# Last heads of an output projection tile by tile, experts' splits beside them, and the experts' loop turned by one step

## The chip, the cores and the metric

The kernel runs on one core of one Trainium2 chip. The metric is the device time of one execution in microseconds, as the median of several runs; less is better.

## What is computed

The kernel is one decoder layer on 896 tokens (16 sequences of 56, width 512): a self attention, a cross attention with 32 heads of 128 over 1556 keys, and a mixture of 64 experts of rank 16. The change touches only what follows the cross attention:

```python
x = x + cross_attention_heads @ Wo            # 32 heads, each 128 x 512
xn = layernorm(x)
scores = xn @ Wr.T                            # 64 experts
top_vals, top_idx = top_k(scores, 16)
G = scatter(softmax(top_vals))                # gates, 0 elsewhere
h = einsum('nd,krd->nkr', xn, A)              # 64 experts x rank 16 = 1024 columns
out = einsum('nkr,kdr->nd', h * G[:, :, None], B) * 2.0
x = x + out
```

## The kernel before

Stages run one after the other, each in a block of its own with one program for each engine: TensorE (PE), VectorE (DVE), ScalarE (ACT), GpSimd (POOL) and SyncE (SP, which issues the transfers). Nothing is planned by a tool: each engine runs its instructions in the order written, and semaphores hold them where one needs another's work. The stage of this case is the last, `output_and_experts`.

Every matrix product is made of three (`mm3`, L83 to L88): each fp32 operand is split into a high part, rounded by ACT, and a low part, the difference, and PE multiplies high by high, high by low and low by high. So each operand costs a copy on ACT and a subtraction on POOL or DVE before PE may use it.

*Output projection.* The 896 tokens are seven tiles of 128 (`NTT`), and each tile has a bank of PSUM of its own, so that all seven accumulate over the 32 heads. One head is 21 matmuls: 7 tiles by 3 products. The heads go in pairs through two sets of buffers (`k` = 0 and 1). SP loads the head's weights and outputs (L1338 to L1352), ACT makes the high parts (L1406, L1407), POOL the weights' low part (L1387), DVE the outputs' low part (L1445). ACT starts the split of head n when PE has ended head n-2 (`head_ok`, which two no-ops put ahead by two at the start). Seven matmuls of zeros open the accumulations before the first head (L1534) and seven close them after the last (L1544); the semaphore `acc_ok` follows the last of these. Between the heads' loads SP places five other transfers (`parts`): the experts' first weights `er` in two, the second weights `eb` in two, and the residual `x1`, each after three pairs of heads.

*Between.* After its last head ACT makes the high parts of `er` (L1410, four) and `eb` (L1412, eight), and POOL their low parts (L1390, L1393). DVE adds the residual to the seven banks (L1449), and then waits for the last of POOL's low parts (`e_lo`) before it does anything else. SP loads tile 0 of the sum into `xt` by a transfer when all seven are added.

*Experts.* For each tile: `normalize` (DVE with two small steps on POOL, from `xt`), `turn_tokens` (PE transposes, 4), `tokens` (ACT high part, DVE low part of the transposed tokens), `router_and_h` (PE: 12 matmuls of 64 columns, then 24 of 512), `route` (DVE with ACT: the 16 largest scores and their gates), `gated` (DVE, two), `turn_gated` (PE transposes, 8), `back` (ACT) and `gated_low` (DVE), `experts_out` (PE, 24 matmuls of 512 columns), `result` (DVE), and the store. The loop's order is

```python
            with pe.Fori(0, NTT - 1) as i:
                turn_tokens(i + 1)
                turn_gated(i)
                experts_out(i)
                router_and_h(i + 1)
            with dve.Fori(0, NTT - 1) as i:
                normalize(i + 1)
                gated(i)
                gated_low(i)
                tokens(i + 1)
                result(i)
                route(i + 1)
```

## Time and profile before

| | |
|---|---|
| time, median of 3 runs | 3062.43 us (3061.52 to 3068.78) |
| the profiled execution's own time | 3066.52 us |
| its span in the trace | 3064.7 us |
| the last stage in it | 2769.5 us to the end, 295 us |
| its heads, from the first matmul to the last | 2776.7 to 2931.4 us |
| its experts, from the first product to the last | 2949.9 to 3060.8 us |

Times in the trace are microseconds from the start of the span, and all rows quoted are from the one profiled execution. A busy share says how long an engine had an instruction in work, and not whether anybody waited for it; the rows of the timeline say that. TensorE's clock is granted at one of two levels, 2.4 GHz (1.00 in the column PEclk) and 1.2 GHz (0.50); a value between is a stretch that has both.

### The profile page before, as it was taken

How to read it: one execution, taken by the hardware profiler on the slowest of the kernel's cores; microseconds unless marked ns; L12 is line 12 of the kernel's file. 1: busy time of each engine (PE TensorE's matmuls, PEld its weight loads, DVE VectorE, ACT ScalarE, POOL GpSimd, SP SyncE). 2: the span in 40 equal slices, each digit the busy share in tenths (PEclk: the TensorE clock that was granted, in tenths of full speed). 3: DMA queues.
4: the chain of work that ended last, by engine and by line, in shares of the span. 5: the costliest groups of instructions: out<-in, count | busy, mean ns of one | idle time of the engine just before them, and what ended most of it. 6: DMA issues, size and time to landing. Idle time of an engine off the chain costs nothing. (4 is left out here: it accounts for less than half of the span.)

```text
span 3064.7 us, 53262 instructions
## 1 busy us (share of the span) xinstructions
PE 2892.5 (94%) x17066; PEld 2640.4 (86%) x17066; DVE 2160.0 (70%) x2651; ACT 1735.7 (57%) x2709; POOL 1579.0 (52%) x1163
## 2 busy tenths in 40 slices
PE   7996988999999999999999999999999999988978
PEld 6775978999999998999999999999899999976866
DVE  4552235888878888888788888888888878882334
ACT  2332334766666666666676666666666666662321
POOL 0002222657564667666575757466766656562230
PEclk9997999999999999999999999999999999998989
DMA  1015641112120212111111212021211111104521
GB/s 60 29 31 195 240 177 48 40 50 61 22 61 21 61 24 68 40 41 40 42 40 51 57 25 61 21 61 29 64 40 42 40 42 40 26 10 155 188 74 41
DMA packets 279316, 188.21 MB, mean 61 GB/s; under 512 B 217516, under 2 KB 248732, under 8 KB 277932
## 3 DMA queue, kind: packets, MB, share of 16 engines
q1 hardware_dynamic: 264096, 149.43, 17.6%
q10 hardware_dynamic: 14172, 32.51, 2.9%
q8 instruction: 145, 2.38, 0.3%
q0 software_dynamic: 816, 3.19, 0.3%
q14 instruction: 87, 0.71, 0.1%
HBM read 130.57 MB, written 50.86 MB: 59 GB/s over the span
## 5 line engine op out<-in xcount | busy, mean ns | idle before, releaser
L893 POOL TENSOR_TENSOR ca_keysum<-ca_keysum,ca_weights 128x448 f32<-128x448 f32 (+1 forms) x704 | 1120.6, 1592 | 59.7
L1070 DVE TENSOR_TENSOR ca_weights_lo<-ca_weights,ca_weights_hi 128x896 fp32r<-128x896 f32 x384 | 581.8, 1525 | 56.5 <-ACT ca_weights_hi L950 56.0
L932 ACT ACTIVATE ca_weights<-ca_bank 128x448 f32<-128x448 f32 (+1 forms) x832 | 443.8, 542 | 251.1 <-PE ca_bank L88 239.6
L1038 DVE TENSOR_TENSOR ca_keymax<-ca_bank,ca_keymax 128x448 f32<-128x448 f32 (+1 forms) x704 | 437.6, 622 | 72.7 <-ACT ca_weights L932 50.1
L1049 DVE TENSOR_TENSOR ca_weights<-ca_weights,ca_max_wide 128x1792 f32<-128x1792 f32 (+1 forms) x256 | 419.2, 1659 | 77.5 <-PE ca_max_wide L1217 77.5
L86 PE MATMUL ca_bank<-split_w_hi,split_ctx_hi 128*128 128x256 f32 x1536 | 443.0, 288 | 5.2 <-DVE ca_keymax L1038 3.8
L88 PE MATMUL ca_bank<-split_w_hi,split_ctx_lo 128*128 128x256 f32 x1536 | 431.1, 281 | 0.0
L87 PE MATMUL ca_bank<-split_w_lo,split_ctx_hi 128*128 128x256 f32 x1536 | 430.1, 280 | 0.0
L950 ACT ACTIVATE ca_weights_hi<-ca_weights 128x896 fp32r<-128x896 f32 x384 | 364.5, 949 | 104.5 <-PE ca_out L88 88.7
L890 POOL TENSOR_TENSOR ca_keysum<-ca_weights 128x448 f32<-128x448 f32 x64 | 74.3, 1161 | 615.6 <-ACT ca_weights L938 615.6
L86 PE MATMUL ca_bank<-split_ctx_hi,split_w_hi 128*128 128x384 f32 (+1 forms) x1024 | 356.0, 348 | 9.3 <-DMA ca_ident<-ident 9.3
L938 ACT ACTIVATE ca_weights<-ca_weights 128x1792 f32<-128x1792 f32 (+1 forms) x256 | 354.3, 1411 | 4.6 <-DVE ca_weights L1049 4.5
L88 PE MATMUL ca_bank<-split_ctx_hi,split_w_lo 128*128 128x384 f32 (+1 forms) x1024 | 348.7, 341 | 0.0
L87 PE MATMUL ca_bank<-split_ctx_lo,split_w_hi 128*128 128x384 f32 (+1 forms) x1024 | 347.9, 340 | 0.0
L86 PE MATMUL ca_bank<-ca_q_hi,ca_k_hi 128*128 128x448 f32 (+1 forms) x832 | 309.8, 372 | 35.4 <-DVE ca_v_lo L1029 31.9
L881 POOL TENSOR_TENSOR split_ctx_lo<-split_ctx_raw,split_ctx_hi 128x384 fp32r<-128x384 f32 (+1 forms) x240 | 239.8, 1031 | 190.3 <-ACT split_ctx_hi L916 190.2
L88 PE MATMUL ca_bank<-ca_q_hi,ca_k_lo 128*128 128x448 f32 (+1 forms) x832 | 308.4, 371 | 0.0
L87 PE MATMUL ca_bank<-ca_q_lo,ca_k_hi 128*128 128x448 f32 (+1 forms) x832 | 308.0, 370 | 0.0
L86 PEld LDWEIGHTS ca_bank<-split_w_hi,split_ctx_hi 128*128 128x128 f32 x1536 | 288.9, 188 | 20.0 <-DVE ca_keymax L1038 20.0
L86 PE MATMUL ca_out<-ca_weights_hi,ca_v_hi 128*128 128x448 f32 x768 | 286.4, 373 | 17.1 <-issue 9.9
L87 PEld LDWEIGHTS ca_bank<-split_w_lo,split_ctx_hi 128*128 128x128 f32 x1536 | 290.0, 189 | 0.0
L88 PEld LDWEIGHTS ca_bank<-split_w_hi,split_ctx_lo 128*128 128x128 f32 x1536 | 288.9, 188 | 0.0
(183 smaller groups left out, 5589.4 us busy)
## 6 DMA issues: line engine op xcount, KB each, us to landing
split_ctx_raw<-ctx SPq DMA_DIRECT2D x45, 768.0 KB, 5.8
q<-qp_q_stage_hi ACTq DMA_DIRECT2D x32, 448.0 KB, 2.5
q<-qp_q_stage_lo ACTq DMA_DIRECT2D x32, 448.0 KB, 2.6
ca_q_hi<-q SPq DMA_DIRECT2D x64, 224.0 KB, 3.4
ca_q_lo<-q SPq DMA_DIRECT2D x64, 224.0 KB, 3.7
oT<-ca_out_stage SPq DMA_DIRECT2D x64, 224.0 KB, 2.8
oe_o_raw<-oT SPq DMA_DIRECT2D x32, 448.0 KB, 3.4
split_ctx_raw<-ctx SPq DMA_DIRECT2D x15, 696.0 KB, 4.6
```

The lines of the kernel that those rows point to most:

```text
L86: nc.tensor.matmul(out, a[0], b[0], start=start, stop=False)
L87: nc.tensor.matmul(out, a[0], b[1], start=False, stop=False)
L88: return nc.tensor.matmul(out, a[1], b[0], start=False, stop=stop)
L881: nc.gpsimd.tensor_tensor(clo[:, c, s], craw[:, g % 2, c, 0:GW[g]], chi[:, c, s].bitcast(F32), ALU.subtract).then_inc(c_lo, 1)
L890: nc.gpsimd.tensor_tensor(su[:], pr[:, 0], pr[:, 1], ALU.add).then_inc(sum_ok, 1)
L893: nc.gpsimd.tensor_tensor(su[0:w], su[0:w], pr[0:w, c], ALU.add).then_inc(sum_ok, 1)
L932: nc.scalar.activation(pr[0:w, c], bank[0:w, c % NBANK, 0:NQ], ACT.Copy).then_inc(s_out, 1)
L938: nc.scalar.activation(pr[0:w, c0:c1], pr[0:w, c0:c1], ACT.Exp).then_inc(exp_ok, 1)
L950: nc.scalar.activation(pth[:, pair_slots(p)], pr[:, c:c + 2], ACT.Copy).then_inc(hi_ok, 1)
L1038: nc.vector.tensor_tensor(mx[0:w], bank[0:w, c % NBANK, 0:NQ], pr[0:w, 0] if c == 1 else mx[0:w], ALU.max).then_inc(max_ok, 1)
L1049: nc.vector.tensor_tensor(pr[0:w, c0:c1], pr[0:w, c0:c1], wide[0:w, 0:NQ].unsqueeze(1).broadcast_to([w, c1 - c0, NQ]), ALU.subtract).then_ ...
L1070: nc.vector.tensor_tensor(ptl[:, s], pr[:, c:c + 2], pth[:, s].bitcast(F32), ALU.subtract).then_inc(lo_ok, 1)
```

## The change

Four things change, all in `output_and_experts`:

- The 14 matmuls of zeros are gone. The first head's first product opens each accumulation, and the last head's last product closes it.
- Heads 0 to 29 run as before. Heads 30 and 31 run tile by tile: for each tile the six matmuls of both heads (`last_heads`), each tile with a signal of its own, after a wait for both heads' splits. The transposes of tile 0 (`turn_tokens(0)`) stand ahead of the seventh tile's. DVE adds the residual to each tile as it is signalled, and takes the statistics of tiles 0 and 1 straight from the sum, with no transfer.
- The splits of `er` and `eb` stand beside the last twelve heads: ACT does one after each of heads 20 to 27, DVE (not POOL any more) the low parts of `er` after heads 21 to 24, POOL those of `eb`, in pairs of two, after heads 25 to 28. SP's five other transfers come after two pairs of heads each, and not three.
- The experts' loop is turned: PE does `turn_gated(i)`, `router_and_h(i + 1)`, `turn_tokens(i + 2)`, `experts_out(i)`, and DVE `gated_low(i)`, `normalize(i + 2)`, `route(i + 1)`, `gated(i + 1)`, `tokens(i + 2)`, `result(i)`. The loop has one turn fewer, and the last two tiles are written out.

```diff
--- before.py
+++ after.py
@@ -1279,8 +1279,9 @@
+        NP = H2 // 2
+        LOOP = NP - 6
         idn = m.sb("ident", [P, P])
-        zero = m.sb("zero", [P, D], F32R)
...
@@ -1342,55 +1343,60 @@
             parts = [(er[:, 0:2], w_er[:, 0:2], e_in), (er[:, 2:4], w_er[:, 2:4], e_in),
                      (eb[:, 0:4], w_eb[:, 0:4], e_in), (eb[:, 4:8], w_eb[:, 4:8], e_in),
                      (x2[:], x1.rearrange("(n p) d -> p n d", p=P), x_in)]
+            def heads(i):
+                for k in range(2):
+                    sp.wait_ge(w_lo, i * 2 + k + 1)
+                    sp.wait_ge(o_lo, i * 2 + k + 1)
+                    sp.dma_start(wr[:, k], w_o[i * 2 + (k + 2)]).then_inc(w_in[k], 16)
+                    sp.dma_start(orw[:, k], oT_dram[:, i * 2 + (k + 2)]).then_inc(w_in[k], 16)
+
             for n, (dst, src, arrived) in enumerate(parts):
...
+                with sp.Fori(2 * n, 2 * n + 2) as i:
+                    heads(i)
                 sp.dma_start(dst, src).then_inc(arrived, 16)
-            sp.wait_ge(x2_ok, NTT)
+            with sp.Fori(2 * len(parts), NP - 1) as i:
+                heads(i)
+            sp.wait_ge(x2_ok, 3)
             sp.nop().then_inc(load_go, 1)
-            sp.dma_start(xt[:], x2[:, 0]).then_inc(t_in, 16)
-            sp.wait_ge(xn_ok, 1)
-            sp.nop().then_inc(load_go, 1)
-            sp.dma_start(xt[:], x2[:, 1]).then_inc(t_in, 16)
+            sp.dma_start(xt[:], x2[:, 2]).then_inc(t_in, 16)
 
             def tile(i, more):
                 sp.wait_ge(res_ok, i + 1)
                 sp.nop().then_inc(load_go, 1)
                 sp.dma_start(xres[:], x2[:, i]).then_inc(res_in, 16)
                 if more:
-                    sp.wait_ge(xn_ok, i + 2)
+                    sp.wait_ge(xn_ok, i + 3)
                     sp.nop().then_inc(load_go, 1)
-                    sp.dma_start(xt[:], x2[:, i + 2]).then_inc(t_in, 16)
+                    sp.dma_start(xt[:], x2[:, i + 3]).then_inc(t_in, 16)
                 sp.wait_ge(res_ok, i + 2)
                 sp.nop().then_inc(load_go, 1)
                 sp.dma_start(out_rows[bass.ds(i * P, P)], res[:]).then_inc(stored, 16)
 
-            with sp.Fori(0, NTT - 2) as i:
+            with sp.Fori(0, NTT - 3) as i:
                 tile(i, True)
-            for t in range(NTT - 2, NTT):
+            for t in range(NTT - 3, NTT):
                 tile(t, False)
             sp.wait_ge(stored, 16 * (NTT + 1))
 
         @block.gpsimd
         def _(pool):
-            nc.gpsimd.memset(zero[:].bitcast(F32), 0.0).then_inc(zero_ok, 1)
             nc.gpsimd.memset(neghalf[:], -0.5)
             nc.gpsimd.memset(eps[:], EPS)
-            with pool.Fori(0, H2 // 2) as i:
+
+            def low_head(i, k):
+                pool.wait_ge(w_hi, i * 4 + (2 * k + 1))
+                nc.gpsimd.tensor_tensor(wl[:, k], wr[:, k], wh[:, k].bitcast(F32), ALU.subtract).then_inc(w_lo, 1)
+
+            with pool.Fori(0, LOOP) as i:
                 for k in range(2):
-                    pool.wait_ge(w_hi, i * 4 + (2 * k + 1))
-                    nc.gpsimd.tensor_tensor(wl[:, k], wr[:, k], wh[:, k].bitcast(F32), ALU.subtract).then_inc(w_lo, 1)
-            for c in range(DC):
-                pool.wait_ge(e_hi, c + 1)
-                nc.gpsimd.tensor_tensor(erl[:, c], er[:, c], erh[:, c].bitcast(F32), ALU.subtract).then_inc(e_lo, 1)
-            for c in range(KC):
-                pool.wait_ge(e_hi, DC + c + 1)
-                nc.gpsimd.tensor_tensor(ebl[:, c], eb[:, c], ebh[:, c].bitcast(F32), ALU.subtract).then_inc(e_lo, 1)
+                    low_head(i, k)
+            for n in range(2 * (NP - LOOP)):
+                low_head(LOOP + n // 2, n % 2)
+                if n in (5, 6, 7, 8):
+                    c = 2 * (n - 5)
+                    pool.wait_ge(eb_hi, n - 4)
+                    nc.gpsimd.tensor_tensor(ebl[:, c:c + 2], eb[:, c:c + 2], ebh[:, c:c + 2].bitcast(F32),
+                                            ALU.subtract).then_inc(eb_lo, 1)
...
@@ -1399,17 +1405,23 @@
 
         @block.scalar
         def _(act):
-            with act.Fori(0, H2 // 2) as i:
+            def head(i, k):
+                act.wait_ge(w_in[k], i * 32 + 32)
+                act.wait_ge(head_ok, i * 2 + k + 1)
+                nc.scalar.activation(wh[:, k], wr[:, k], ACT.Copy).then_inc(w_hi, 1)
+                nc.scalar.activation(oh[:, k], orw[:, k], ACT.Copy).then_inc(w_hi, 1)
+
+            with act.Fori(0, LOOP) as i:
                 for k in range(2):
-                    act.wait_ge(w_in[k], i * 32 + 32)
-                    act.wait_ge(head_ok, i * 2 + k + 1)
-                    nc.scalar.activation(wh[:, k], wr[:, k], ACT.Copy).then_inc(w_hi, 1)
-                    nc.scalar.activation(oh[:, k], orw[:, k], ACT.Copy).then_inc(w_hi, 1)
+                    head(i, k)
             act.wait_ge(e_in, 16 * 5)
-            for c in range(DC):
-                nc.scalar.activation(erh[:, c], er[:, c], ACT.Copy).then_inc(e_hi, 1)
-            for c in range(KC):
-                nc.scalar.activation(ebh[:, c], eb[:, c], ACT.Copy).then_inc(e_hi, 1)
+            for n in range(2 * (NP - LOOP)):
+                head(LOOP + n // 2, n % 2)
+                if n < DC:
+                    nc.scalar.activation(erh[:, n], er[:, n], ACT.Copy).then_inc(er_hi, 1)
+                elif n < DC + KC // 2:
+                    c = 2 * (n - DC)
+                    nc.scalar.activation(ebh[:, c:c + 2], eb[:, c:c + 2], ACT.Copy).then_inc(eb_hi, 1)
 
...
@@ -1428,35 +1440,56 @@
...
+            def tile(i, following, after):
+                back(i)
+                if following:
+                    front(i + 1)
+                if after:
+                    tokens(i + 2)
+
             tokens(0)
             front(0)
-            with act.Fori(0, NTT - 1) as i:
-                back(i)
-                tokens(i + 1)
-                front(i + 1)
-            back(NTT - 1)
+            tokens(1)
+            with act.Fori(0, NTT - 2) as i:
+                tile(i, True, True)
+            tile(NTT - 2, True, False)
+            tile(NTT - 1, False, False)
 
         @block.vector
         def _(dve):
             dve.nop().then_inc(res_ok, 1)
-            with dve.Fori(0, H2 // 2) as i:
+            def low_head(i, k):
+                dve.wait_ge(w_hi, i * 4 + (2 * k + 2))
+                nc.vector.tensor_tensor(ol[:, k], orw[:, k], oh[:, k].bitcast(F32), ALU.subtract).then_inc(o_lo, 1)
+
+            with dve.Fori(0, LOOP) as i:
                 for k in range(2):
-                    dve.wait_ge(w_hi, i * 4 + (2 * k + 2))
-                    nc.vector.tensor_tensor(ol[:, k], orw[:, k], oh[:, k].bitcast(F32), ALU.subtract).then_inc(o_lo, 1)
+                    low_head(i, k)
+            for n in range(2 * (NP - LOOP)):
+                low_head(LOOP + n // 2, n % 2)
+                if n in (1, 2, 3, 4):
+                    dve.wait_ge(er_hi, n)
+                    nc.vector.tensor_tensor(erl[:, n - 1], er[:, n - 1], erh[:, n - 1].bitcast(F32), ALU.subtract).then_inc(er_lo, 1)
             dve.wait_ge(x_in, 16)
-            dve.wait_ge(acc_ok, 1)
-            for t in range(NTT):
+
+            def residual(t):
+                dve.wait_ge(acc_ok, t + 1)
                 nc.vector.tensor_tensor(x2[:, t], ps[:, t], x2[:, t], ALU.add).then_inc(x2_ok, 1)
-            dve.wait_ge(e_lo, DC + KC)
-
-            def normalize(i):
-                dve.wait_ge(t_in, i * 16 + 16)
-                nc.vector.bn_stats(stat[:], xt[:]).then_inc(stats, 1)
+
+            def statistics(i, tile):
+                nc.vector.bn_stats(stat[:], tile).then_inc(stats, 1)
                 dve.wait_ge(stats, i + 1)
                 dve.nop().then_inc(passed, 1)
                 nc.vector.bn_aggr(mv[:], stat[:]).then_inc(meanvar, 1)
+
+            def scaled(i, tile):
                 dve.wait_ge(rstd_ok, i + 1)
-                nc.vector.tensor_scalar(xn[:], xt[:], mv[:, 0:1], rstd[:, 0:1], ALU.subtract, ALU.mult).then_inc(xn_ok, 1)
+                nc.vector.tensor_scalar(xn[:], tile, mv[:, 0:1], rstd[:, 0:1], ALU.subtract, ALU.mult).then_inc(xn_ok, 1)
+
+            def normalize(i):
+                dve.wait_ge(t_in, i * 16 - 16)
+                statistics(i, xt[:])
+                scaled(i, xt[:])
 
...
+            def tile(i, following, after):
+                gated_low(i)
+                if after:
+                    normalize(i + 2)
+                if following:
+                    route(i + 1)
+                    gated(i + 1)
+                if after:
+                    tokens(i + 2)
+                result(i)
+
+            residual(0)
+            dve.wait_ge(x2_ok, 1)
+            statistics(0, x2[:, 0])
+            residual(1)
+            scaled(0, x2[:, 0])
+            for t in range(2, NTT - 1):
+                residual(t)
             tokens(0)
+            residual(NTT - 1)
+            statistics(1, x2[:, 1])
+            scaled(1, x2[:, 1])
             route(0)
-            with dve.Fori(0, NTT - 1) as i:
-                normalize(i + 1)
-                gated(i)
-                gated_low(i)
-                tokens(i + 1)
-                result(i)
-                route(i + 1)
-            gated(NTT - 1)
-            gated_low(NTT - 1)
-            result(NTT - 1)
+            gated(0)
+            tokens(1)
+            with dve.Fori(0, NTT - 2) as i:
+                tile(i, True, True)
+            tile(NTT - 2, True, False)
+            tile(NTT - 1, False, False)
 
         @block.tensor
         def _(pe):
             for _ in range(2):
                 pe.nop().then_inc(head_ok, 1)
             pe.nop().then_inc(stored, 16)
-            pe.wait_ge(zero_ok, 1)
-
-            for t in range(NTT):
-                nc.tensor.matmul(ps[:, t], zero[:, 0:P], zero[:], start=True, stop=False)
-            with pe.Fori(0, H2 // 2) as i:
+
+            def head(i, k, first):
+                pe.wait_ge(w_lo, i * 2 + k + 1)
+                pe.wait_ge(o_lo, i * 2 + k + 1)
+                for t in range(NTT):
+                    s = slice(t * P, (t + 1) * P)
+                    last = mm3(nc, ps[:, t], (oh[:, k, s], ol[:, k, s]), (wh[:, k], wl[:, k]), first, False)
+                last.then_inc(head_ok, 1)
+
+            def last_heads(t):
+                s = slice(t * P, (t + 1) * P)
                 for k in range(2):
-                    pe.wait_ge(w_lo, i * 2 + k + 1)
-                    pe.wait_ge(o_lo, i * 2 + k + 1)
-                    for t in range(NTT):
-                        s = slice(t * P, (t + 1) * P)
-                        last = mm3(nc, ps[:, t], (oh[:, k, s], ol[:, k, s]), (wh[:, k], wl[:, k]), False, False)
-                    last.then_inc(head_ok, 1)
-            for t in range(NTT):
-                last = nc.tensor.matmul(ps[:, t], zero[:, 0:P], zero[:], start=False, stop=True)
-            last.then_inc(acc_ok, 1)
-            pe.wait_ge(e_in, 16 * 5)
-            pe.wait_ge(x2_ok, NTT)
-            pe.wait_ge(e_lo, DC + KC)
+                    last = mm3(nc, ps[:, t], (oh[:, k, s], ol[:, k, s]), (wh[:, k], wl[:, k]), False, k == 1)
+                last.then_inc(acc_ok, 1)
 
...
+            def tile(i, following, after):
+                turn_gated(i)
+                if following:
+                    router_and_h(i + 1)
+                if after:
+                    turn_tokens(i + 2)
+                experts_out(i)
+
+            head(0, 0, True)
+            head(0, 1, False)
+            with pe.Fori(1, NP - 1) as i:
+                for k in range(2):
+                    head(i, k, False)
+            pe.wait_ge(w_lo, H2)
+            pe.wait_ge(o_lo, H2)
+            for t in range(NTT - 1):
+                last_heads(t)
             turn_tokens(0)
+            last_heads(NTT - 1)
+            pe.wait_ge(x2_ok, NTT)
+            pe.wait_ge(er_lo, DC)
+            pe.wait_ge(eb_lo, KC // 2)
             router_and_h(0)
-            with pe.Fori(0, NTT - 1) as i:
-                turn_tokens(i + 1)
-                turn_gated(i)
-                experts_out(i)
-                router_and_h(i + 1)
-            turn_gated(NTT - 1)
-            experts_out(NTT - 1)
+            turn_tokens(1)
+            with pe.Fori(0, NTT - 2) as i:
+                tile(i, True, True)
+            tile(NTT - 2, True, False)
+            tile(NTT - 1, False, False)
```

## Rows read from the trace of the kernel before

**Rows 1.** Busy time of each engine in seven stretches, with granted clock.

```profile
core 0: us, PE busy (x) PEld busy (x) DVE busy (x) ACT busy (x) POOL busy (x), PEclk, DMA share, GB/s
2577.30:2579.30 2.00, 0.01 (x1) 0.00 (x0) 2.00 (x4) 1.66 (x3) 2.00 (x2) 1.00 0.03 3
2580.00:2583.40 3.40, 3.40 (x11) 2.98 (x11) 3.00 (x3) 1.09 (x2) 3.32 (x2) 0.52 1.10 303
2776.70:2781.40 4.70, 4.70 (x11) 3.73 (x12) 1.43 (x1) 0.84 (x2) 1.28 (x1) 0.50 0.71 212
2922.00:2931.40 9.40, 9.40 (x44) 7.76 (x43) 1.45 (x1) 9.33 (x14) 8.07 (x4) 1.00 0.33 125
2935.00:2949.90 14.90, 1.10 (x5) 0.73 (x5) 4.65 (x9) 0.60 (x1) 10.43 (x10) 0.51 0.13 49
2949.90:2955.50 5.60, 5.60 (x19) 5.02 (x20) 1.96 (x12) 0.57 (x2) 0.00 (x0) 0.50 0.03 10
3010.00:3040.00 30.00, 28.13 (x141) 22.23 (x139) 13.01 (x41) 3.90 (x9) 1.49 (x4) 1.00 0.12 44
```

**Rows 2.** The chain that ended last, from the heads on: start, duration, what.

```profile
2934.90 9.78 POOL oe_eb_lo L1393 x8
...
2944.70 0.70 DVE oe_stat L1454
...
2949.89 0.42 PE oe_ps L86
...
3060.53 0.24 PE oe_ps L88
```

**Rows 3.** Timeline at the last two heads: start, duration, engine, what, idle before.

```profile
2921.87 0.39 PE L86 MATMUL oe_ps<-oe_wo_hi,oe_o_hi 128*128 128x512 f32 x1
...
2922.07 0.63 ACT L1406 ACTIVATE oe_wo_hi<-oe_wo_raw 128x512 fp32r<-128x512 f32 x1 [3.28 <-PE oe_ps L88]
...
2922.78 1.30 POOL L1387 TENSOR_TENSOR oe_wo_lo<-oe_wo_raw,oe_wo_hi 128x512 fp32r<-128x512 f32 x1 [3.46 <-ACT oe_wo_hi L1406]
...
2923.58 1.45 DVE L1445 TENSOR_TENSOR oe_o_lo<-oe_o_raw,oe_o_hi 128x896 fp32r<-128x896 f32 x1 [3.31 <-ACT oe_o_hi L1407]
...
2931.39 1.75 PE L1544 MATMUL oe_ps<-oe_zero 128*128 128x512 f32 x7
...
2933.26 1.29 DVE L1449 TENSOR_TENSOR oe_x<-oe_ps,oe_x 128x512 f32<-128x512 f32 x2 [8.23 <-PE oe_ps L1544]
```

**Rows 4.** Timeline of one turn of the experts' loop.

```profile
2959.53 0.60 PE L1553 MATMUL oe_ps<-oe_ident,oe_xn 128*128 128x128 f32 x4
...
2959.96 1.17 PE L1572 MATMUL oe_ps<-oe_ident,oe_gated 128*128 128x128 f32 x8
...
2961.97 0.50 PE L86 MATMUL oe_ps<-oe_eb_hi,oe_gatedT_hi 128*128 128x512 f32 x1 [0.85 <-DVE oe_gatedT_lo L1502]
...
2967.70 0.19 PE L86 MATMUL oe_ps<-oe_er_hi,oe_xnT_hi 128*128 128x64 f32 x1
...
2969.53 0.23 DVE L1470 MAX8 oe_top<-oe_router 128x8 f32<-128x64 f32 x1 [0.76 <-ACT oe_router L1417]
...
2974.30 0.40 PE L88 MATMUL oe_ps<-oe_er_hi,oe_xnT_lo 128*128 128x512 f32 x1
...
2974.84 1.28 DVE L1496 TENSOR_TENSOR oe_gated<-oe_ps,oe_gate 128x512 f32<-128x512 f32 x2
...
2974.98 0.66 PE L1553 MATMUL oe_ps<-oe_ident,oe_xn 128*128 128x128 f32 x4 [0.28 <-DVE oe_xn L1459]
...
2977.65 0.50 PE L86 MATMUL oe_ps<-oe_eb_hi,oe_gatedT_hi 128*128 128x512 f32 x1 [0.81 <-DVE oe_gatedT_lo L1502]
```

**Rows 5.** Groups of instructions of the last stage: busy, mean ns, idle before.

```profile
L1445 DVE TENSOR_TENSOR oe_o_lo<-oe_o_raw,oe_o_hi 128x896 fp32r<-128x896 f32 x32 | 46.3, 1447 | 113.6 <-ACT oe_o_hi L1407 113.6
...
L1410 ACT ACTIVATE oe_er_hi<-oe_er_raw 128x1088 fp32r<-128x1088 f32 x4 | 4.1, 1098 | 0.0
```

**Rows 6.** Transfers: KB each, median us from issue to landing.

```profile
oe_o_raw<-oT SPq DMA_DIRECT2D x32, 448.0 KB, 3.4
...
oe_x<-x SPq DMA_DIRECT2D x1, 1792.0 KB, 9.8
```

More of the change, by code:

```diff
@@ L1320, in output_and_experts @@
         w_hi, w_lo, o_lo, head_ok, acc_ok = (m.sem(n) for n in ("wo_hi", "wo_lo", "o_lo", "head", "accumulated"))
-        zero_ok, load_go, res_in = m.sem("zeros_set"), m.sem("load_issued"), m.sem("residual_in")
-        e_hi, e_lo = m.sem("experts_hi"), m.sem("experts_lo")
+        load_go, res_in = m.sem("load_issued"), m.sem("residual_in")
+        er_hi, er_lo, eb_hi, eb_lo = (m.sem(n) for n in ("er_hi", "er_lo", "eb_hi", "eb_lo"))
         t_in, stats, passed, meanvar, vareps, rstd_ok, xn_ok = (m.sem(n) for n in (
@@ L1344, in _ @@
                      (x2[:], x1.rearrange("(n p) d -> p n d", p=P), x_in)]
-            per = (H2 // 2 - 1) // len(parts)
-            for n, (dst, src, arrived) in enumerate(parts):
-                with sp.Fori(n * per, (n + 1) * per) as i:
-                    for k in range(2):
-                        sp.wait_ge(w_lo, i * 2 + k + 1)
-                        sp.wait_ge(o_lo, i * 2 + k + 1)
-                        sp.dma_start(wr[:, k], w_o[i * 2 + (k + 2)]).then_inc(w_in[k], 16)
-                        sp.dma_start(orw[:, k], oT_dram[:, i * 2 + (k + 2)]).then_inc(w_in[k], 16)
+            def heads(i):
[4 more added lines that the diff above has]
+                    sp.dma_start(orw[:, k], oT_dram[:, i * 2 + (k + 2)]).then_inc(w_in[k], 16)
+            for n, (dst, src, arrived) in enumerate(parts):
+                with sp.Fori(2 * n, 2 * n + 2) as i:
+                    heads(i)
                 sp.dma_start(dst, src).then_inc(arrived, 16)
-            sp.wait_ge(x2_ok, NTT)
+            with sp.Fori(2 * len(parts), NP - 1) as i:
+                heads(i)
+            sp.wait_ge(x2_ok, 3)
             sp.nop().then_inc(load_go, 1)
-            sp.dma_start(xt[:], x2[:, 0]).then_inc(t_in, 16)
-            sp.wait_ge(xn_ok, 1)
-            sp.nop().then_inc(load_go, 1)
-            sp.dma_start(xt[:], x2[:, 1]).then_inc(t_in, 16)
+            sp.dma_start(xt[:], x2[:, 2]).then_inc(t_in, 16)
             def tile(i, more):
@@ L1510, in result @@
                 nc.vector.tensor_tensor(res[:], ps[:, 6], xres[:], ALU.add).then_inc(res_ok, 1)
-            normalize(0)
+            def tile(i, following, after):
[15 more added lines that the diff above has]
+                residual(t)
             tokens(0)
+            residual(NTT - 1)
+            statistics(1, x2[:, 1])
+            scaled(1, x2[:, 1])
             route(0)
-            with dve.Fori(0, NTT - 1) as i:
-                normalize(i + 1)
-                gated(i)
-                gated_low(i)
-                tokens(i + 1)
-                result(i)
-                route(i + 1)
-            gated(NTT - 1)
-            gated_low(NTT - 1)
-            result(NTT - 1)
+            gated(0)
[4 more added lines that the diff above has]
+            tile(NTT - 1, False, False)
         @block.tensor
```

## The prediction, made before the changed kernel ran

> **What bounds the kernel now.** I read the table of busy time by stretches first, then the chain that ended last, then the timeline at the two places where that table shows TensorE (PE) not full. While the heads run, PE is never idle and its clock is at 2.4 GHz: 9.40 of 9.40 us. Between the last head and the experts it works 1.10 of 14.9 us. In the experts' loop it is busy 28.13 of 30 us, also at 2.4 GHz, with DVE at 13.01 and ACT at 3.90 [rows 1]. So PE sets the time but for one hole and a few small waits in each turn. The chain names what fills the hole: POOL's eight low parts of `eb`, 9.78 us, and then DVE's statistics of tile 0 at 2944.70, which had nothing else to wait for [rows 2].
>
> The sum needs two segments of PE's time: from the end of head 29, which is where head 30 begins, 2921.87, to the first product of the experts, 2949.89; and from there to the end of the last product, 3060.53 + 0.24 = 3060.77 [rows 2, 3]. They are 28.0 and 110.9 us.
>
> **The first segment after the change.** ACT starts the split of head 31 when head 29 is done, as before: 2922.07. DVE's low part ends at 2923.58 + 1.45 = 2925.03 [rows 3]. Before, PE worked on head 30 meanwhile. Now head 30 waits for both splits, because each tile takes both heads. So PE stands for 2925.1 - 2921.9 = 3.3 us: a wait that the change adds. Queued behind it are only PE's own products; ACT and POOL have nothing to do for PE's end at that place, as the experts' splits are over by then.
>
> Then come the same 42 products, 2931.39 - 2921.87 = 9.5 us, and four transposes between, 2959.96 - 2959.53 = 0.43 us [rows 3, 4]. DVE adds tile t while PE works on t+1: a tile is 9.52/7 = 1.36 us for PE, and two additions take 1.29 us [rows 3], so DVE keeps up, and the statistics of tile 0 (in the loop some 2 us with POOL's steps, part of the 5.3 us below) fit before the sixth tile ends. Only the seventh addition is bare: the last product's pass, the addition of 0.65 us and the hand-over, together 0.9 us. I set 3.3 + 9.5 + 0.4 + 0.9 = 14.1 us.
>
> The clock is the third term. A wait of 2 us of PE, 2577.3 to 2579.3, was followed by a stretch from 2580.0 to 2583.4 with the clock at 0.52 [rows 1]. The new wait is longer. Such a stretch costs half of its length, 1.7 us; after the long holes the clock came back 4.7 and 5.6 us into the work [rows 1], which would cost 2.4 and 2.8. The new wait lies nearest to the 2 us one; I take 1.5 us, as a part of the stretch may fall on the wait itself, with 0 and 2.8 as ends. After: 14.1 + 1.5 = 15.6 us; gain 28.0 - 15.6 = 12.4 us. The seven closing products of zeros, 1.75 us [rows 3], are inside this.
>
> **The splits that move.** They lay on the chain; now they lie beside heads, and each engine must stay inside a head's 9.52/2 = 4.76 us. ACT: 0.63 + 0.94 + 1.10 = 2.7 us. DVE: 1.45 us and a part of `er` 1088 wide, by the rate of the 896 wide one 1.447 x 1088/896 = 1.76, together 3.2 us. POOL: 1.30 us and two of `eb`, 9.78/8 x 2 = 2.45, together 3.75 us [rows 2, 3, 5]. A split is needed 4.76 us after ACT starts it and is ready after 2925.03 - 2922.07 = 3.0, so there are 1.6 us to spare, besides. Price: nothing. If that cover were gone, POOL, the fullest, would add what it runs over 4.76 in four heads. The transfers come after four heads each, not six. A head's load goes out some 3.2 us after the split begins and is wanted 2 x 4.76 after the split began, so it has 6.3 us for its 3.4. The load of `x1`, 9.8 us, used to be last; now a head's load is issued 4.76 us behind it. Queued wholly behind it, that load lands 9.8 - 4.76 + 3.4 = 8.4 us after its issue, 2.1 late, of which 1.6 are spare [rows 6]. I take 0.2 us, between 0 and 2.1.
>
> **The zeros at the start.** The first head began at 2776.7 because its split came then, so the seven opening products were hidden. They did run PE before it; the clock rose 4.7 us into the heads. After the long hole with only 1.1 us of work in it, it rose 5.6 us into the work [rows 1]. So their loss costs at most (5.6 - 4.7)/2 = 0.5 us; I take 0.2. By the Trainium skill (TensorE: Matmul & The Clock Gate, Part 1: The HAM clock gate), idleness throttles the array and only work releases it; by it the opening zeros were a help and the new wait is a harm. The rows agree for the harm, 1.2 GHz behind a 2 us wait, and both are in the sum by the rows.
>
> **The loop.** One turn lasts 2977.65 - 2961.97 = 15.7 us. PE's own work in it: `experts_out` 2967.70 - 2961.97 = 5.7, `router_and_h` from 2967.70 to the end of the last product's own pass, 9.52/42 = 0.23 after 2974.30, 6.8, and twelve transposes at 0.43 for four, 1.3: 13.8 us. The other 1.9 are PE's waits, first for DVE's `xn` and `gated`, and then for the low part of the transposed gates (0.28 and 0.81 by the idle column, the rest within the transposes' busy time) [rows 4]. Turned, every one of these has a stretch of products between producer and user. I walk DVE from the start of `turn_gated(i)`: result of the tile before to 1.1, low gates 1.3 to 2.6; then `normalize` and `route`, which with their waits took 2974.84 - 2969.53 = 5.3 us, to about 8; `gated` 1.3 to 9.3; `tokens` to 10. PE wants the low gates at about 0.9 + 6.8 + 0.4 = 8.1, the normalized tile at 7.7, `gated` at 13.8. The closest is the normalized tile: low gates 2.6 and 2.5 of normalizing, 5.1 against 7.7. So a turn is 13.8 us.
>
> Five turns and the ends, from the first product: `router_and_h(0)` 6.8, transposes 0.4, a wait for the second gated half and for tile 1's tokens, about 1.6 with the transposes in it, then 6.8 + 0.4 + 5.7: 21.8 us. Four full turns: 55.2. The turn without `turn_tokens`: 13.4. The last tile: transposes, splits and products, as 2961.97 - 2959.96 = 2.0, less the second tile's share, 1.9, and 5.7: 7.6. Together 98.0 and 0.2 for the last pass, against 110.9. Gain 12.7 us; of the 110.9, about 2.8 were the low clock after the hole.
>
> **Sum.** 12.4 + 12.7 - 0.2 - 0.2 = 24.7 us off the span of 3064.7: 3040.0. The profiled execution's own time is 1.8 us above its span, and 4.1 us above the median of the runs, 3062.43; off that median the forecast is 3037.7, rounded to 3038. 0.3%, about 9 us, is what a measurement of this kernel can tell from none.
>
> **Rivals.**
> *The turned loop does not run at PE's pace* (7%): the turn stays near 15.7 us. For it: the programs are longer, and PE's branch back now stands where no wait covers it. Against: the heads' loop branches back too, and two heads take 9.52 us for 42 products, with nothing over [rows 3]. Then only the first segment and the vanished low clock stand, 12.4 + 2.8 - 0.4 = 14.8: 3048. Beside it, the Trainium skill (Runtime: NRT & Kernel Launch, Instruction fetch mechanics) warns that a taken branch can force a fetch that stalls; by that rule, in a loop with five turns, the time would come out here, between 3038 and 3048.
>
> *The heads starve* (6%): an engine with splits beside the heads, or the transfers of x1 and the experts among them, runs over. Four heads by 2.5 us, one POOL part each: 10 us, 3048. Against: 1.0 us of room on POOL, and 1.6 in the split [rows 3, 5].
>
> *The clock stays low through the short products and waits up to the first turn* (5%): the new wait and the waits of 0.9 and 1.6 us follow one another; 1.2 GHz over the 9.5 and the first 20 us would double some 25 us of products in place of 3: about 11 us, 3049.
>
> *Slower than before* (2%): the clock is at 1.2 GHz through much of the loop. PE then needs 27.6 for 13.8 us of products. The gain of 25 is gone when 50 us of the new 98 are at that clock; the whole loop would give 3038 + 90 = 3128. For it: the stretches at 1.2 GHz each side of this stage. Against: the old loop, with more waits, kept 1.00 [rows 1].
>
> **Chances.** The forecast as summed holds 80%, the rest as above. Its bounds: all unknown costs at their best, 1.5 + 0.4 less, 3036, and some 2 us of the runs' own spread, 3034; all at their worst, 1.3 + 1.9 + 0.3 more, 3042. The range reaches to 3047, towards the cases at 3048. Faster by over 0.3% are the forecast and most of three rivals, which all lie at 3048 or 3049 before 3053: 0.93. Within 0.3%, where two of them run together: 0.05. Slower: 0.02.
>
> **What would show it.** PE waits once for some 3.3 us ahead of head 30, and 1.2 GHz follows for about 3.4 us. No wait of PE ahead of heads 20 to 29, and one below 0.5 us behind the load of `x1`. Experts' first product about 14 to 16 us after head 29's end. Turns of 13.8 us with no idle of PE inside. If the turn is 14.5 or more, the walk of DVE or the branch was wrong; if heads 20 to 30 are not 4.76 us apart, the splits or transfers were.

## The result, and the profile after

The changed kernel takes 3041.6 us, the median of five runs from 3034.2 to 3045.3, beside 3065.6 of five for the kernel before (3061.5 to 3068.8): ratio 0.9921, 95% interval 0.9902 to 0.9940. That is 24.0 us less, where 24.7 were forecast, and that they lie so near is in part luck: the prediction started from a median of 3062.4, which two more runs of the kernel before moved up by 3.1, and off 3062.4 the changed kernel gains 20.8. The span of the profiled execution is 3043.1 us in place of 3064.7, 21.6 less; this is what the sum can be held against. Most of this text is on the 3 us between the sum and that span, and on how far traces of one kernel differ.

The stretches that answer to [rows 1], of the changed kernel: the wait ahead of head 30, the last heads behind it, the experts' start, and four turns of the loop.

```profile
core 0: us, PE busy (x) PEld busy (x) DVE busy (x) ACT busy (x) POOL busy (x), PEclk, DMA share, GB/s
2776.50:2780.90 4.40, 4.36 (x10) 3.47 (x11) 1.53 (x1) 0.41 (x1) 1.03 (x1) 0.50 0.70 186
2922.30:2925.40 3.10, 0.00 (x0) 0.00 (x0) 1.42 (x1) 1.47 (x2) 1.26 (x1) 0.81 0.00 0
2925.50:2931.10 5.60, 5.60 (x13) 4.38 (x14) 1.72 (x4) 0.00 (x0) 0.73 (x2) 0.50 0.00 0
2931.10:2939.10 8.00, 7.25 (x34) 5.65 (x32) 5.16 (x9) 0.60 (x1) 0.03 (x1) 1.00 0.18 67
2941.40:2944.80 3.40, 3.40 (x10) 2.62 (x9) 1.97 (x13) 0.35 (x1) 0.00 (x0) 0.51 0.00 0
...
2957.00:3012.00 55.00, 55.00 (x289) 46.16 (x287) 28.35 (x84) 9.03 (x20) 2.95 (x8) 1.00 0.14 53
```

In the loop PE is busy 55.00 of 55 us. The hole of 15 us is a wait of 3.1 and one below 1 us. But the clock was at 1.2 GHz for 5.6 us of work behind the wait, and once more for 3.4 us in the experts' first products.

The timeline of the same places, to be laid beside [rows 3]: the split of head 31, the wait, tile 0's transposes, the last tile's sum, the first expert product.

```profile
2922.38 0.63 ACT L1411 ACTIVATE oe_wo_hi<-oe_wo_raw 128x512 fp32r<-128x512 f32 x1 [3.28 <-PE oe_ps L88]
...
2923.88 1.42 DVE L1463 TENSOR_TENSOR oe_o_lo<-oe_o_raw,oe_o_hi 128x896 fp32r<-128x896 f32 x1 [3.31 <-ACT oe_o_hi L1412]
...
2925.45 0.77 PE L86 MATMUL oe_ps<-oe_wo_hi,oe_o_hi 128*128 128x512 f32 x1 [3.16 <-DVE oe_o_lo L1463]
...
2936.35 0.60 PE L1598 MATMUL oe_ps<-oe_ident,oe_xn 128*128 128x128 f32 x4
...
2938.39 0.69 DVE L1477 TENSOR_TENSOR oe_x<-oe_ps,oe_x 128x512 f32<-128x512 f32 x1
...
2939.13 0.30 PE L86 MATMUL oe_ps<-oe_er_hi,oe_xnT_hi 128*128 128x64 f32 x1 [0.78 <-DVE oe_x L1477]
```

One turn of the new loop, beside [rows 4]: from one `experts_out` to the next, 2970.79 - 2956.99 = 13.8 us, with no idle time noted at any of PE's rows.

```profile
2956.99 0.48 PE L86 MATMUL oe_ps<-oe_eb_hi,oe_gatedT_hi 128*128 128x512 f32 x1
...
2962.70 1.04 PE L1617 MATMUL oe_ps<-oe_ident,oe_gated 128*128 128x128 f32 x8
...
2963.49 0.28 PE L86 MATMUL oe_ps<-oe_er_hi,oe_xnT_hi 128*128 128x64 f32 x1
...
2970.43 0.60 PE L1598 MATMUL oe_ps<-oe_ident,oe_xn 128*128 128x128 f32 x4
...
2970.79 0.48 PE L86 MATMUL oe_ps<-oe_eb_hi,oe_gatedT_hi 128*128 128x512 f32 x1
```

### The profile page after: what moved, and what is told of

Its sections match the earlier page's. It is cut to its first block and busy times, and to the rows that moved or that the text cites. A ratio compares the mean times of both kernels' runs of the same rounds, so it can differ in the third digit from the quotient of the medians.

```text
span 3043.1 us, 53147 instructions
## 1 busy us (share of the span) xinstructions
PE 2884.8 (95%) x17052; PEld 2636.2 (87%) x17052; DVE 2167.4 (71%) x2655; ACT 1734.3 (57%) x2705; POOL 1570.7 (52%) x1154
```

## The experiments

All times below called *stage* are read from a trace, from the first product of head 0 to the end of the span: 288.1 us before, 266.5 in the first trace of the changed kernel. What lies ahead of the stage is the same in all kernels, yet head 0 begins anywhere between 2770.2 and 2779.6 us, as much as several of the changes are worth, and no run shows why. So the stage tells what the ratios can't, but each stage is one trace, and two traces differ by up to 1 us at the start alone: behind head 0's first product the clock stays at 1.2 GHz for 3.4 to 5.3 us, with the seven opening products of zeros (loop alone, first row: 3.4 us; before: 4.9) as without them (all at once, second row: 5.3 us).

```profile
2770.60:2774.00 3.40, 3.40 (x8) 2.71 (x9) 1.43 (x1) 0.56 (x1) 1.08 (x1) 0.51 0.58 211
2775.50:2780.80 5.30, 5.28 (x13) 4.15 (x14) 1.44 (x1) 0.78 (x1) 1.28 (x1) 0.50 0.75 239
```

| kernel | stage, us | first head to first expert product | rest of PE | ratio to before, interval |
|---|---|---|---|---|
| before | 288.1 | 173.2 | 110.9 | |
| changed, first trace | 266.5 | 162.6 | 100.0 | 0.9921 (0.9902 to 0.9940) |
| front alone | 272.2 | 159.7 | 108.5 | 0.9955 (0.9939 to 0.9972) |
| loop alone | 278.8 | 172.5 | 102.4 | 0.9963 (0.9950 to 0.9975) |
| wait filled | 262.4 | 160.1 | 98.4 | 0.9915 (0.9898 to 0.9931) |
| no wait | 259.8 | 156.0 | 99.9 | 0.9901 (0.9884 to 0.9917) |
| changed, again | 262.8 | 160.4 | 98.4 | 0.9928 (0.9907 to 0.9949) |
| warm start | 264.7 | 160.8 | 100.0 | 0.9941 (0.9921 to 0.9961) |
| all three | 256.1 | 153.8 | 98.4 | 0.9907 (0.9891 to 0.9923) |
| splits after | 280.0 | 174.2 | 101.9 | 0.9980 (0.9968 to 0.9992) |
| x1 last | 263.3 | 160.9 | 98.4 | 0.9929 (0.9909 to 0.9949) |
| no zeros, else before | 288.2 | 173.3 | 110.9 | 0.9999 (0.9984 to 1.0014) |
| all at once | 268.0 | 162.7 | 101.4 | 0.9949 (0.9932 to 0.9965) |
| changed, third | 267.2 | 163.2 | 100.0 | one run |

**The two halves.** Front alone is the changed kernel with the old order of the loop:

```diff
-            turn_tokens(1)
-            with pe.Fori(0, NTT - 2) as i:
-                tile(i, True, True)
-            ...
+            with pe.Fori(0, NTT - 1) as i:
+                turn_tokens(i + 1)
+                turn_gated(i)
+                experts_out(i)
+                router_and_h(i + 1)
```

and the like on DVE, ACT and SP. Loop alone is the kernel before with `tile` as above on all four.

> All of the change but the turned loop: zeros gone, last heads by tiles, splits beside the heads, statistics of tile 0 from the sum; the experts' loop in its old order. By the sum, the segment from head 29's end to the first expert product is what the changed kernel has, 17 us in place of 28, and the loop keeps turns of 15.7 us; the low clock at the loop's start shrinks from 5.6 us to about 3. Together about 12.5 us off the kernel before, ratio 0.996. If the gains of the two halves are not independent (the loop needs the early tiles of the front), this one gives less than 10 and the loop alone less than 9.

> The kernel before with only the experts' loop turned; the hole after the heads stays, with the low clock after it. By the sum: turns of 13.8 us in place of 15.7, about 10 us off, ratio 0.997, and 5.6 us at 1.2 GHz at the loop's start as before. The rival, that the branch back costs something where no wait covers it, gives turns above 14.5 and less than 6 us off.

The loop alone takes 9.3 us off the stage, with turns of 13.78 to 13.80 us; the branch back costs nothing that these turns show. The front alone takes off 15.9 us, with turns of 15.64: 3 us more than expected. Together 25.2, and the changed kernel took off 21.6. The reason is in the clock of the front alone, at its wait and in the 30 us behind it:

```profile
2917.50:2920.60 3.10, 0.00 (x1) 0.03 (x1) 1.42 (x1) 1.47 (x2) 1.26 (x1) 1.00 0.00 0
2920.60:2950.60 30.00, 28.37 (x140) 22.90 (x141) 15.16 (x40) 3.42 (x8) 1.50 (x4) 1.00 0.10 36
```

The same wait, 3.16 us, and the clock never left 2.4 GHz. In the changed kernel the same 30 us have 0.85 and 125 products:

```profile
2925.40:2955.40 30.00, 28.76 (x125) 23.34 (x126) 16.36 (x46) 3.34 (x8) 2.23 (x6) 0.85 0.07 27
```

**Is the low clock the wait's, or the program's?** Two kernels ran with the halves: one that fills the wait with products nobody reads (first cut below), one that has no wait (second cut).

```diff
+            pe.wait_ge(er_lo, DC)
+            for _ in range(13):
+                nc.tensor.matmul(ps[:, 7], erh[:, 0, 0:P], erh[:, 1, 0:BANK], start=True, stop=True)
             pe.wait_ge(w_lo, H2)
             pe.wait_ge(o_lo, H2)
```

> The changed kernel with 13 products into the eighth bank, which nobody reads, while PE waits for head 31's split. The wait stays as long, only PE is not idle in it. Theory: the 3.2 us of idleness bring the 6.8 us at 1.2 GHz behind it, which cost 2.8 us; filled, the clock stays at 2.4 GHz, products of the last heads pass at 0.23 us from the first on, and the span falls by 2.8 us, by 4.5 if the second low stretch, 3.4 us at 2941 to 2945, hangs on the same wait. Rival: the low stretch is owed to something else, such as the splits or the transfers, and nothing changes, or the 13 products add up to 0.5 us.

```diff
+            pe.wait_ge(w_lo, H2 - 1)
+            pe.wait_ge(o_lo, H2 - 1)
+            for t in range(5):
+                one_head(t, 0)
             pe.wait_ge(w_lo, H2)
             pe.wait_ge(o_lo, H2)
-            for t in range(NTT - 1):
+            for t in range(5):
+                one_head(t, 1).then_inc(acc_ok, 1)
+            for t in range(5, NTT - 1):
                 last_heads(t)
```

> The changed kernel, where head 30's products of the first five tiles run ahead of the wait for head 31's split, and head 31's of these tiles behind it. The wait of 3.2 us goes, and with it the low clock: 3.2 + 2.8 = 6.0 us, less about 0.5 for DVE, which then has five tiles' sums 0.68 us apart and ends the last one later. Expected 5 to 6 us off the changed kernel. If the low clock stays though no wait is left, only 2.5 us.

Filled, there is no low clock and the stage is 262.4 us, 4.1 less. Without the wait it is 259.8, 6.7 less, though a stretch of 3.4 us at 1.2 GHz still came, 1.3 us behind the wait of 1.1 us ahead of the first expert product. The 30 us from the last heads on, filled and without the wait:

```profile
2924.80:2954.80 30.00, 28.60 (x145) 23.64 (x146) 18.56 (x50) 3.94 (x9) 2.25 (x6) 1.00 0.07 27
2919.90:2949.90 30.00, 28.50 (x139) 23.32 (x138) 18.79 (x49) 5.42 (x11) 3.53 (x7) 0.94 0.07 27
```

Both fit the theory, and neither proves it, as the front alone had no low clock with its wait left in. The medians don't help: filled, 3041.0 us, which is the changed kernel's 3041.6 within the spread; without the wait, 3036.4. So the changed kernel ran again as it was.

> The changed kernel once more, unaltered, for its trace. In its first trace two stretches at 1.2 GHz, 6.8 and 3.4 us long, lay behind the wait of 3.2 us ahead of head 30; in the kernel with the front alone the same wait of 3.16 us had none behind it. Theory: whether and how long the clock falls behind a wait of this size differs from execution to execution, so that this trace shows another sum of low stretches between 2920 and 2950, between 0 and 10 us, with the stage shorter by half of the difference. Rival: the low clock belongs to this program (the turned loop behind the wait), and the same 6.8 and 3.4 us are back.

> The changed kernel a third time, for its trace: again the wait of 3.16 us ahead of head 30, and either no stretch at 1.2 GHz behind it (stage 262.8 us) or one of some us (up to 266.5).

The second trace, at the wait and behind it, and then the third:

```profile
2925.90:2929.00 3.10, 0.00 (x1) 0.03 (x1) 1.42 (x1) 1.47 (x2) 1.26 (x1) 1.00 0.00 0
2929.00:2959.00 30.00, 28.81 (x146) 23.75 (x147) 18.51 (x49) 3.95 (x9) 2.24 (x6) 1.00 0.07 27
```

```profile
2923.50:2926.60 3.10, 0.00 (x0) 0.00 (x0) 1.42 (x1) 1.47 (x2) 1.26 (x1) 0.87 0.00 0
2926.60:2956.60 30.00, 28.78 (x124) 23.34 (x125) 16.25 (x45) 3.34 (x8) 2.23 (x6) 0.84 0.07 27
```

One program, one wait to the hundredth, and 0 or some 4.6 us of cost. The second trace's stage of 262.8 us is also within 0.4 of the filled kernel's: what filling is worth, beyond a good draw, isn't shown. Seven traces in all have this wait of 3.16 to 3.17 us. The clock fell in both stretches in three (changed, first and third, and warm start: 6.8 and 3.4 us), once for 3.4 us in one (x1 last), and not at all in three (changed, again; front alone; splits after, this one judged only on the 8 us before its next hole). In all four of these traces where it fell, it fell first inside the wait, 2.0 to 2.8 us after PE had stopped. That ties the first fall to PE's idleness; whether 3 us of it bring one differs from execution to execution of one program, and what decides it no run here shows. The cause of the second stretch is open: it began 2.2 to 2.4 us after the wait of 0.78 us ahead of the router's products, only in the three traces that had the long first stretch, while four traces have that same 0.78 us and nothing behind it (changed, again; front alone; wait filled; x1 last).

**The start.** Eighteen products of zeros ahead of head 0, on a tile that POOL clears.

```diff
+            pe.wait_ge(warm_ok, 1)
+            for _ in range(18):
+                nc.tensor.matmul(ps[:, 7], warm[:, 0:P], warm[:], start=True, stop=True)
             head(0, 0, True)
```

> The changed kernel with 18 products of zeros into the eighth bank ahead of head 0, while PE waits for the first transfer (the kernel before had 7, of 3.4 us). At 1.2 GHz one takes 0.43 us. Theory: with PE busy from 2770 to the first head the clock rises before that head, which then runs at 2.4 GHz from its first product: 4.4 us at 1.2 GHz go, 2.2 us gained. Rival: products of zeros do not raise the clock, or they end late; then nothing or a loss of up to 1 us.

The trace agrees: the zeros run from 2767.7, the clock rises among them, and head 0 has 2.4 GHz from its first product, although PE stood for 1.7 us between.

```profile
2767.70:2775.50 7.80, 6.12 (x18) 4.60 (x18) 1.43 (x1) 2.47 (x4) 1.59 (x3) 0.76 0.57 193
2775.60:2780.00 4.40, 4.40 (x20) 3.63 (x21) 1.52 (x1) 0.37 (x1) 0.98 (x1) 1.00 0.67 212
```

The stage is 264.7 us beside the 266.5 and 267.2 of the two traces that drew the same low stretches: 1.8 to 2.5 us. It is also half of the 3.4 to 5.3 us at 1.2 GHz that the other traces have there. The ratio, 0.9941, doesn't show it; 2 us are less than it can tell.

**All three together**, with the first router product no longer behind the last tile's sum:

```diff
-            for t in range(2, NTT - 1):
+            for t in range(2, 5):
                 residual(t)
             tokens(0)
-            residual(NTT - 1)
+            for t in range(5, NTT):
+                residual(t)
```

and on PE `x2_ok` at 5 ahead of `router_and_h(0)`, at 7 behind it.

> The kernel without the wait, with the warm start, and with the first router products no longer held by the last tile's sum (DVE makes tile 0's tokens ahead of the last two additions). From the 259.8 us that the stage took without the wait: 2.2 off for the warm start, 0.7 for the additions, 1.7 for the low stretch of 3.4 us if it does not come. Expected 255 to 258 us for the stage, 9 to 11 off the changed kernel, ratio to the kernel before 0.9885.

The stage is 256.1 us, as expected, with no low clock from the first head on and 0.11 us between the last heads' product and the experts' first.

```profile
2770.20:2774.60 4.40, 4.40 (x19) 3.63 (x20) 1.44 (x1) 0.78 (x1) 1.29 (x1) 1.00 0.65 194
2914.00:2944.00 30.00, 29.48 (x150) 24.15 (x149) 19.57 (x50) 5.34 (x11) 3.53 (x7) 1.00 0.07 27
```

Its median is 3033.9 us, that of the changed kernel beside it 3042.6. The ratio to the kernel before is 0.9907, where 0.9885 was expected: that is outside the interval, so the runs gained less than was expected, though the stage did what it should. Its interval overlaps those of the kernel without the wait and of the changed kernel. So that it is the fastest rests on the traces: 3.7 us below the kernel without the wait, of which 1.6 are the other's low stretch.

**The splits.** ACT's and POOL's experts' splits go behind their last head again, and POOL takes back DVE's low parts of `er` as well, as in the kernel before. So this run undoes two things at once: the place of the splits, and DVE's share in them. The first lines of POOL's part of the edit:

```diff
             for n in range(2 * (NP - LOOP)):
                 low_head(LOOP + n // 2, n % 2)
-                if n in (5, 6, 7, 8):
-                    ...
+            for c in range(DC):
+                pool.wait_ge(er_hi, c + 1)
+                nc.gpsimd.tensor_tensor(erl[:, c], er[:, c], erh[:, c].bitcast(F32), ALU.subtract).then_inc(er_lo, 1)
```

> The changed kernel with the experts' splits where they were, after ACT's and POOL's last head, and POOL making both low parts. POOL starts at about 2925 and needs 10.3 us for er and 9.8 for eb, so that the first expert product comes at about 2945.5 in place of 2939.1, and PE stands for 7 us and more ahead of it, with the low clock behind: 6 to 9 us slower than the changed kernel. If the move of the splits is worth nothing because the sums hold the experts anyway, less than 2 us.

It is 13.5 us slower in the stage than the first trace, 17.2 than the second: far more than expected. The timeline shows what I had left out:

```profile
2924.74 10.26 POOL L1397 TENSOR_TENSOR oe_er_lo<-oe_er_raw,oe_er_hi 128x1088 fp32r<-128x1088 f32 x4 [0.57 <-ACT oe_er_hi L1424]
...
2934.95 9.24 POOL L1400 TENSOR_TENSOR oe_eb_lo<-oe_eb_raw,oe_eb_hi 128x1024 fp32r<-128x1024 f32 x4
...
2945.02 0.55 DVE L1487 TENSOR_SCALAR oe_xn<-oe_x,oe_meanvar,oe_rstd 128x512 f32<-128x512 f32 x1 [15.68 <-POOL oe_rstd L1406]
...
2945.62 1.11 PE L1598 MATMUL oe_ps<-oe_ident,oe_xn 128*128 128x128 f32 x4 [11.91 <-DVE oe_xn L1487]
```

POOL's queue holds not only the splits but, behind them, the two small steps of tile 0's normalizing. DVE waits 15.7 us for them with five additions queued behind, and PE stands in front of the transposes with the seventh tile behind it. From the first head to the first expert product it takes 174.2 us, where the old order with the same splits behind the heads takes 172.5 (loop alone): with POOL not free the tiles one by one gain nothing and may lose some 1 us, which is near what two traces differ by.

**The transfer.** `x1`'s load goes behind the last head's load.

> The changed kernel with the load of x1 behind the last head's load, as in the kernel before; the four transfers of the experts' weights stay after two pairs of heads each. In five traces PE waited once, for 0.4 to 0.9 us, some 10 us after x1's load was issued. Theory: that wait is x1's load ahead of a head's, and goes; 0.4 to 0.9 us. Rival: the experts' weights closer together cause it, and it stays. DVE's first sum could wait for x1 in its place: it is issued at about 2917, lands 9.8 us later, and is wanted at 2926.6, so at most 0.3 us.

The wait of the changed kernel is PE's at 2883.95, its chain leads back to a transfer issued 4.3 us after the load of `x1`:

```profile
2873.09 7.74 DMA oe_o_raw<-oT
```

```profile
2883.95 0.47 PE L86 MATMUL oe_ps<-oe_wo_hi,oe_o_hi 128*128 128x512 f32 x1 [0.40 <-DVE oe_o_lo L1463]
```

7.7 us in place of the usual 3.4 [rows 6]. With `x1` last the wait is gone, as is any other between heads, and DVE's first sum is not late. Nine of the ten traces with the load in the middle have the wait, 0.3 to 0.9 us; the kernel without the wait ahead of head 30 has none. The four weights' transfers, closer together than before, cost nothing.

**The zeros alone**, taken out of the kernel before: first and last products open and close the sums.

> The kernel before without its 14 products of zeros, and nothing else. Theory: worth nothing, ratio 1.000, with the experts' first product where it was, as the closing seven (1.75 us) end 12 us ahead of POOL's last low part, and the opening seven lie in the wait for the first transfer. In the changed kernel, where POOL's work is gone from that place, they would count. If they were worth their 1.75 us here too, the hole shrinks.

Stage 288.2 beside 288.1, ratio 0.9999, as expected. The chain, as in [rows 2], runs over POOL's low parts; PE only waits longer, 15.8 us in place of 14.2. Whether the closing seven would cost their 1.75 us in the changed kernel, where POOL's work no longer covers them, no run shows.

```profile
2936.70 9.77 POOL oe_eb_lo L1391 x8
...
2946.50 0.71 DVE oe_stat L1452
```

**The tiles one by one.** Heads 30 and 31 as all others, and one signal:

```diff
+            head(NP - 1, 0, False)
             pe.wait_ge(w_lo, H2)
             pe.wait_ge(o_lo, H2)
-            for t in range(NTT - 1):
-                last_heads(t)
+            ...                                  # head 31, all tiles, then acc_ok
             turn_tokens(0)
-            last_heads(NTT - 1)
```

> The changed kernel with heads 30 and 31 as all others, one signal after the last, and DVE's seven additions and tile 0's tokens behind it; zeros gone, splits beside the heads and turned loop stay. No wait ahead of head 30 (3.2 us less), but after the last product DVE needs seven additions of 0.65 us, 2 us for tile 0's normalizing and 0.7 for its tokens: about 7.9 us of hole in place of 1.2. By the sum 3.5 us slower than the changed kernel at equal clock; a hole of 7.9 us brings 3.4 to 6.8 us at 1.2 GHz with certainty where the changed kernel had 0 to 10. Stage 266 to 268 us. If it is not slower than 263, the tiles one by one were worth nothing with their wait.

The stage is 268.0 us. PE waits 3.4 and 2.5 us ahead of the experts and not at all ahead of head 30:

```profile
2934.61 1.12 PE L1598 MATMUL oe_ps<-oe_ident,oe_xn 128*128 128x128 f32 x4 [3.42 <-DVE oe_xn L1487]
...
2938.20 0.42 PE L86 MATMUL oe_ps<-oe_er_hi,oe_xnT_hi 128*128 128x64 f32 x1 [2.47 <-DVE oe_x L1477]
```

Of the 5.2 us over the changed kernel's trace without low clock, 3.0 are the low clock behind the first expert product (rest of PE 101.4 in place of 98.4) and about 2 the order, where 3.5 were expected. The tiles one by one are worth a little in themselves; their larger worth comes once their own wait is gone, 259.8.

## Why the prediction was right, and where it was not

- **The hole.** Predicted: 3.3 + 9.5 + 0.4 + 0.9 = 14.1 us from head 29's end to the first expert product, without the clock. Measured in the trace without low clock: 2940.05 - 2925.68 = 14.4 (head 29's last product starts 0.39 before 2925.84, its end in the record, and passes 0.23 after that start). The wait is 3.16 us, the last sum's 0.78. Right. (The working has two slips of 0.1 us, which change nothing: 2925.1 - 2921.9 is 3.2, and the terms given as 21.8 add up to 21.7.)
- **The clock behind the wait.** The step "I take 1.5 us ... with 0 and 2.8 as ends" failed. Two of three traces of the same kernel had 6.8 us and 3.4 us at 1.2 GHz, some 1.2 us of it inside the wait: (10.2 - 1.2)/2 = 4.5 us; the third had none. The term was taken as one stretch of up to 5.6 us; what came was one of 6.8 and a second, of which the working has nothing. In the first trace it costs 4.5 where 1.5 were put down, and this is all of the 3 us between 24.7 and 21.6: the hole is 2939.13 - 2922.13 = 17.0 us and not 15.6 (head 29's end taken as above), the rest 100.0 and not 98.2. The trace that drew nothing has 288.1 - 262.8 = 25.3, where the sum without its 1.5 gives 26.2; 0.7 of the difference is its wait for `x1`, 0.9 us and not 0.2. In the rule of the Trainium skill cited there (TensorE: Matmul & The Clock Gate, Part 1: The HAM clock gate) idleness throttles the array; four of the traces with the wait agree, and three show the same idleness without it. The rival that the clock stays low through the short products came true in part, with 10.2 us in place of the forecast's 3 and the rival's 25. Its price is that of a stretch 25 us long, 11 us; 25 us of products at full clock, doubled as its words say, would cost 25.
- **The splits.** Costed at nothing beside the heads: right, no wait of PE ahead of heads 20 to 29 but `x1`'s. But POOL's pairs took 3.24 us each beside the heads, where they take 9.24/4 = 2.31 alone: 1.3 + 3.24 = 4.5 of a head's 4.76 us. The cover was 0.3 us and not the 1.0 that I worked out.

```profile
2900.09 1.44 DVE L1463 TENSOR_TENSOR oe_o_lo<-oe_o_raw,oe_o_hi 128x896 fp32r<-128x896 f32 x1 [3.31 <-ACT oe_o_hi L1412]
2900.54 3.24 POOL L1398 TENSOR_TENSOR oe_eb_lo<-oe_eb_raw,oe_eb_hi 128x1024 fp32r<-128x1024 f32 x1
2904.05 1.29 POOL L1388 TENSOR_TENSOR oe_wo_lo<-oe_wo_raw,oe_wo_hi 128x512 fp32r<-128x512 f32 x1 [0.27 <-ACT oe_wo_hi L1411]
```

The pair starts while DVE's own subtraction has 2901.53 - 2900.54 = 1.0 us to go, and takes 0.93 us longer than alone. So the likely cause is that POOL's subtraction doesn't get on beside DVE's; no run was made to separate it from the rest of what goes on there.

- **The load of x1.** 0.2 us with ends 0 and 2.1; it cost 0.4 in the first trace, 0 to 0.9 in others. Inside the ends, and the sign that the prediction gave, below 0.5 us, holds for some traces only.
- **The opening zeros.** Costed at 0.2 us; the clock rose 4.4 us into the heads without them, at least 4.7 with them [rows 1], and over all traces there is no difference beyond the spread. They were worth nothing that shows. Eighteen, ending near the first head, are worth 2.
- **The loop.** 13.8 us a turn, 13.4 and 7.6 for the last two, 98.2 from the first product: measured 13.8, 13.43, 7.63 and 98.4 without the low clock. Right, and with it the rivals of the branch and of DVE fall.
- **The two halves add:** 15.9 and 9.3 make 25.2, and the changed kernel without low clock has 25.3; as each stage can differ by 1 us, an agreement to 0.1 is luck.

## What to carry to other kernels

Before work is moved beside other work, walk the queue of the engine that it leaves as well: here the splits on POOL held the next tile's normalizing, and in the new order of the heads to have them gone from there was worth 13 to 17 us, where 6 to 9 were expected. A rotated loop saves exactly PE's waits per turn when other products stand between each producer and its user, and can be summed from one turn's rows. The wait of 3.2 us of PE cost itself and, differing by execution, from nothing to 4.6 us more in low clock; five tiles of the earlier head ahead of it removed the wait, and left one low stretch of 3.4 us in one trace and none in the other.

## What the runs showed that was not expected

- The clock behind the same wait of 3.16 us: 2.4 GHz throughout, or 10.2 us at 1.2 GHz in two stretches, in executions of one program. The difference on the stage is 3.7 and 4.4 us.
- Products of zeros raise the clock as others do, and 1.7 us of idleness between them and the heads didn't lose it.
- POOL's subtraction of 128 x 1024 took 2.31 us with the heads over and 3.24 beside them, overlapping DVE's subtraction by 1.0 us; DVE's of 128 x 1088 took 1.28 us, where the rate of its 896 wide one gave 1.76.
- A load of 448 KB issued 4.3 us behind one of 1792 KB landed after 7.7 us in place of 3.4; in three other traces after 7.8 to 8.2.
